# VectorE's sums of one weight tile interleaved with the quantising passes of the tile before it

## The edit

In the pair loop and in the projection loop VectorE's instructions are put in another order, so that those of the sums (tile j+2, or db+2) alternate with the passes of the tile before. `quantise` is split into `over`, `scaled` and `signed`. Pairs get four `A` buffers, two for each parity of j; the projection's sums read two buffers `As` of their own, and ScalarE fills `As` and `A` by turns. silu and square share a buffer, `acc` and `ost` become single, and the last scale step of a tile loses a copy.

```diff
@@ s_unit, ScalarE's absolute
-            return (A[u % 2], W[(j + 1) % 4], 2048 * x, 8, 256, j % 2,
+            return (A[x if j % 2 else 2 + x], W[(j + 1) % 4], 2048 * x, 8, 256,
...
-                if u >= 2:
+                if 2 <= u < 8 * NPQ or u >= 8 * NPQ + 2 * NPAIR:
                     e.wait_ge(S["af"], u - 1)
+                elif u >= 8 * NPQ + 4:
+                    e.wait_ge(S["af"], u - 3)
@@ VectorE, pairs
             for j in range(NPAIR + 1):
                 if j >= 1:
                     gate(j - 1, 1)
-                if 4 <= j + 1 < NPAIR:
-                    scale_pair(j + 1)
-                    quantise(unit_of_pair(j + 1, 0))
-                    quantise(unit_of_pair(j + 1, 1))
-                if j < NPAIR:
-                    gate(j, 0)
-                if 4 <= j + 2 < NPAIR:
-                    reduce_pair(j + 2)
+                q, u = 4 <= j + 1 < NPAIR, unit_of_pair(j + 1, 0)
+                s = 4 <= j + 2 < NPAIR
+                if q:
+                    scale_pair(j + 1)
+                    over(u)
+                if s:
+                    sum_pair(j + 2, 0)      # A of unit 0, waits for its absolute
+                if q:
+                    over(u + 1)
+                if s:
+                    sum_pair(j + 2, 1)      # A of unit 1, waits for its absolute
+                if q:
+                    scaled(u)
+                if s:
+                    sum_pair(j + 2, 2)
+                if j < NPAIR:
+                    gate(j, 0)
+                if q:
+                    scaled(u + 1)
+                if s:
+                    sum_pair(j + 2, 3)
+                if q:
+                    signed(u)
+                if s:
+                    sum_pair(j + 2, 4)
+                if q:
+                    signed(u + 1)
@@ ScalarE, projection
-            for t in range(NPQ, 16):
-                for x in range(8):
-                    absolute(unit_of_db(t, x))
+            def absolute_sum(t, x):
+                m = 4 * (t - NPQ) + x
+                unit_loaded(e, unit_of_db(t, 0))
+                if m >= 2:
+                    e.wait_ge(S["sf"], m - 1)
+                e.activation(As[x % 2][:, :],
+                             WP[t % 3][:, 2048 * x:2048 * x + 2048], AF.Abs,
+                             scale=2.0).then_inc(S["sb"], 1)
+            for db in range(15):
+                for x in range(4):
+                    if NPQ <= db + 2 < 16:
+                        absolute_sum(db + 2, x)
+                    if NPQ <= db + 1 < 16:
+                        absolute(unit_of_db(db + 1, x))
@@ VectorE, projection
             for db in range(17):
                 if db >= 1:
                     evict_p(db - 1)
-                if NPQ <= db + 1 < 16:
-                    for x in range(4, 8):
-                        quantise(unit_of_db(db + 1, x))
-                if NPQ <= db + 2 < 16:
-                    reduce_db(db + 2)
-                    e.wait_ge(S["scl"], NPAIR + db + 3)
+                q, s = NPQ <= db + 1 < 16, NPQ <= db + 2 < 16
+                if q:
+                    e.wait_ge(S["scl"], NPAIR + db + 2)
+                for x in range(4):
+                    u = unit_of_db(db + 1, x)
+                    if q:
+                        over(u)
+                    if s:
+                        sum_db(db + 2, 3 * x)
+                    if q:
+                        scaled(u)
+                    if s and x < 3:
+                        sum_db(db + 2, 3 * x + 1)
+                    if q:
+                        signed(u)
+                    if s:
+                        sum_db(db + 2, min(3 * x + 2, 10))
```

More of the change, by code:

```diff
@@ L93, in unit_of_db @@
 def unit_of_db(t, x):
-    return 8 * t + x if t < NPQ else 8 * NPQ + 2 * NPAIR + 8 * (t - NPQ) + x
+    return 8 * t + x if t < NPQ else 8 * NPQ + 2 * NPAIR + 4 * (t - NPQ) + x
 def build_nc():
@@ L134, in at @@
         return nc.alloc_sbuf_tensor_at(name, [128, cols], dt, offset=o)
-    mask = at("mask_sb", 256, BF16)
     ones = at("ones_sb", 128, BF16)
     bd = at("bd_sb", 128, F32)
-    idb = at("idb_sb", 128, BF16)
     bq = at("bq_sb", 8, F32)
@@ L146, in build_nc @@
     eps_rms = at("eps_rms", 1, F32)
-    st6 = [at("st6_%d" % i, 24, F32) for i in range(2)]
-    mv = [at("mv_%d" % i, 2, F32) for i in range(2)]
-    lnc = [at("lnc_%d" % i, 4, F32) for i in range(2)]
     Mn = at("Mn", 24, F32)
@@ L190, in build_nc @@
     W = [at("W_%d" % i, 4096, BF16, o=R0 + 8 * i * KB) for i in range(4)]
[L191 to L194, removed]
+    A = [at("A_%d" % i, 2048, BF16, o=o)
+         for i, o in enumerate((R0 + 32 * KB, R0 + 36 * KB, H0 + 124 * KB,
+                                R0 + 42 * KB))]
+    As = [at("As_%d" % i, 2048, BF16, o=R0 + o * KB)
+          for i, o in enumerate((4, 28))]
+    ss_ = [at("ss_%d" % i, 512, BF16, o=R0 + (40 + i) * KB) for i in range(2)]
+    E0 = R0 + 44 * KB
+    mask = at("mask_sb", 256, BF16, o=E0)
+    idb = at("idb_sb", 128, BF16, o=E0 + 512)
+    st6 = [at("st6_%d" % i, 24, F32, o=E0 + 768 + 96 * i) for i in range(2)]
+    mv = [at("mv_%d" % i, 2, F32, o=E0 + 960 + 32 * i) for i in range(2)]
+    lnc = [at("lnc_%d" % i, 4, F32, o=E0 + 1024 + 32 * i) for i in range(2)]
     WP = [at("WP_0", 8192, BF16, o=R0 + 8 * KB),
@@ L197, in build_nc @@
           at("WP_2", 8192, BF16, o=X0 + 16 * KB)]
-    acc = [at("acc_%d" % i, TQ, F32, o=R0 + 4 * i * KB) for i in range(2)]
-    ost = [at("ost_%d" % i, TQ, F32, o=R0 + (24 + 4 * i) * KB)
-           for i in range(2)]
+    acc = at("acc", TQ, F32, o=R0)
+    ost = at("ost", TQ, F32, o=R0 + 24 * KB)
     inv = at("inv", TQ, F32, o=R0 + 40 * KB)
-    assert R0 + 44 * KB <= SB
+    assert R0 + 46 * KB <= SB
     PS = nc.alloc_psum_tensor("PS", [128, 4096], F32)
@@ L236, in s_unit @@
             j, x = u2 // 2, u2 % 2
-            return (A[u % 2], W[(j + 1) % 4], 2048 * x, 8, 256, j % 2,
-                    4 * NPQ + u2)
-        t, x = NPQ + (u2 - 2 * NPAIR) // 8, u2 % 4
+            return (A[x if j % 2 else 2 + x], W[(j + 1) % 4], 2048 * x, 8, 256,
+                    j % 2, 4 * NPQ + u2)
+        t, x = NPQ + (u2 - 2 * NPAIR) // 4, u2 % 4
         return (A[u % 2], WP[t % 3], 2048 * x, 16, 128, t % 2,
@@ L245, in build_nc @@
               "ex", "es", "dv", "nm", "f_mm", "f_ev", "o_mm", "o_ev", "tr", "rs", "rp", "ss", "scl",
-              "ab", "qd", "af", "gu_mm", "si", "hm", "sqr", "sum_mm", "inv_a",
+              "ab", "ov", "qd", "af", "gu_mm", "si", "hm", "sqr", "sum_mm", "inv_a",
               "inv_v", "p_mm", "p_ev", "p_out", "pq_st0", "pq_st1"]
@@ L258, in build_nc @@
              + ["wp_ld%d" % i for i in range(3)]
-             + ["ac_ld%d" % i for i in range(2)]
-             + ["out_st%d" % i for i in range(2)])
+             + ["ac_ld", "out_st", "sb", "sf"])
     with contextlib.ExitStack() as stack:
@@ L273, in build_nc @@
                                      group("ac_st", 2), group("wp_ld", 3))
-        ac_ld, out_st, pq_st = (group("ac_ld", 2), group("out_st", 2),
-                                group("pq_st", 2))
+        ac_ld, out_st, pq_st = S["ac_ld"], S["out_st"], group("pq_st", 2)
         block = stack.enter_context(nc.Block())
@@ L286, in unit_loaded @@
             else:
-                t = NPQ + (u - 8 * NPQ - 2 * NPAIR) // 8
+                t = NPQ + (u - 8 * NPQ - 2 * NPAIR) // 4
                 e.wait_ge(wp_ld[t % 3], 16 * (t // 3 + 1))
@@ L334, in _ @@
             e.wait_ge(S["gu_mm"], 2 * NPAIR)
-            for db in range(2):
-                e.dma_start(out=acc[db][:, :], in_=accd[db, :, :]
-                            ).then_inc(ac_ld[db], 16)
+            e.dma_start(out=acc[:, :], in_=accd[0, :, :]).then_inc(ac_ld, 16)
             for db in range(16):
                 e.wait_ge(S["p_out"], db + 1)
[L340 to L346, removed]
+                e.dma_start(out=out_d[db, :, :], in_=ost[:, :]
+                            ).then_inc(out_st, 16)
+                if db + 1 < 16:
+                    e.dma_start(out=acc[:, :], in_=accd[db + 1, :, :]
+                                ).then_inc(ac_ld, 16)
+            e.wait_ge(out_st, 16 * 16)
         @block.gpsimd
@@ L576, in silu @@
                 if n >= 2:
-                    e.wait_ge(S["hm"], n - 1)
-                e.activation(sl[hf][:, :], bank(gb(hf)), AF.Silu
+                    e.wait_ge(S["sum_mm"], n - 1)
+                e.activation(ss_[hf][:, :], bank(gb(hf)), AF.Silu
                              ).then_inc(S["si"], 1)
@@ L583, in square @@
                 e.wait_ge(S["hm"], n + 1)
-                if n >= 2:
-                    e.wait_ge(S["sum_mm"], n - 1)
-                e.activation(sq[hf][:, :],
+                e.activation(ss_[hf][:, :],
                              Hb[:, j * TQ + hf * 512:j * TQ + hf * 512 + 512],
@@ L652, in _, with scale_view, over, scaled @@
                             ).then_inc(S["bq_set"], 1)
-            def quantise(u):
```

(151 more changed lines are left out.)

## The computation

```python
def ternary_quant(w, g=64):
    w = w.astype(bfloat16); w_g = w.reshape(-1, g)
    scale = clip(mean(abs(w_g), -1, keepdims=True), 1e-08, None)
    q = clip(round(w_g / scale), -1, 1)
    return (q * scale).reshape(w.shape)
xn = layernorm(x)                                  # x: (4, 2048, 2048)
gu = xn @ ternary_quant(w_gate_up).T               # w_gate_up: (16384, 2048)
gate, up = split(gu, 2)
h = silu(gate) * up
ffn = rms_norm(h) @ ternary_quant(w_proj).T        # w_proj: (2048, 8192)
out = x + attention(xn) + ffn
```

## Baseline

| what | value |
|---|---|
| time, median of 3 | 2406.55 us (2406.35 to 2408.75) |
| profiled execution | 2404.69 us; span of its slowest core 2403.1 us |
| TensorE busy / VectorE busy / ScalarE busy | 94% / 73% / 44% of the span |
| VectorE busy in 1200 to 1800 us (pairs) | 529.2 of 600 us, TensorE 581.3 us |
| VectorE busy in 2100 to 2200 us (projection) | 88.2 of 100 us, TensorE 94.6 us |
| TensorE's waits from 1020 us on: scale matmul for VectorE's sums `RS` | 27.5 us, 57 times |
| the same: projection matmul for the signed weight `WP` | 20.6 us, 10 times |
| one `gate`, `Hb<-sl,PS` | 0.68 us |
| the short sums of a pair, `Tr<-Tr` 512 and `RS<-Tr` 256 columns | 0.69 and 0.42 us |
| evicting one projection tile, two VectorE instructions | 1.23 us each |

### Profiler output for the unedited kernel

How to read it: one execution, slowest core, us unless ns; L and a number is a source line. 1 busy time by engine, 2 the same in 40 slices (tenths; PEclk the granted TensorE clock), 3 DMA queues, 4 the chain that set the end, 5 groups by cost and what they waited for, 6 DMA issues and landing times.

```text
span 2403.1 us, 31432 instructions; the slowest of 8 cores (2388.0 to 2403.1 us)
## 1 busy us (share of the span) xinstructions
PE 2251.6 (94%) x10432; PEld 1024.4 (43%) x10432; DVE 1758.7 (73%) x2356; ACT 1059.0 (44%) x1205; POOL 73.8 (3%) x143
## 2 busy tenths in 40 slices
PE   5999999999997879999999999999999999999998
PEld 2444444444443334444444444444444444444443
DVE  5557675665657346688888888888888638888884
ACT  4699554554545201343433333344343224444441
POOL 0000000000000000000000000000000000000000
PEclk9999999999998889999999999999999999999999
DMA  7964454636443795433333434333333145544430
GB/s 219 195 125 114 76 101 79 120 75 115 92 92 74 137 226 137 76 65 70 69 71 70 71 70 71 70 66 66 66 69 70 53 140 118 123 105 101 101 84 35
DMA packets 186876, 232.95 MB, mean 97 GB/s; under 512 B 158048, under 2 KB 158304, under 8 KB 173664
## 3 DMA queue, kind: packets, MB, share of 16 engines
q0 software_dynamic: 20016, 136.32, 31.7%
q1 hardware_dynamic: 164400, 77.85, 12.5%
q10 hardware_dynamic: 2304, 16.78, 2.1%
HBM read 300.12 MB, written 23.07 MB: 134 GB/s over the span
## 4 chain that ended last, share of the span: by engine, by line
DVE 42%; PE 32%; issue 11%; ACT 7%; DMA 6%; DVEq 1%; ACTq 0%; SPq 0%; POOLq 0%
DVE A L661 9%; DVE A L659 9%; PE PS L911 8%; PE PS L1012 7%; ACT A L468 6%; PE PS L977 4%; DVE W L664 3%; DVE Tr L712 3%; DVE Tr L715 3%; PE PS L1056 3%; PE PS L968 2%; PE PS L1087 2%; DVE Tr L685 2%; DVE Tr L682 2%; PE PS L943 2%
## 5 line engine op out<-in xcount | busy, mean ns | idle before, releaser
L1056 PE MATMUL PS<-XT,W 128*128 128x512 bf16 x4096 | 914.6, 379 | 0.0
L1056 PEld LDWEIGHTS PS<-XT,W 128*128 128x128 bf16 x4096 | 400.9, 98 | 477.5
L1087 PE MATMUL PS<-Hb,WP 128*128 128x512 bf16 x2048 | 450.5, 383 | 20.6 <-DVE WP L664 20.6
L468 ACT ACTIVATE A<-W 128x2048 bf16<-128x2048 bf16 x128 | 244.6, 1911 | 433.5 <-DVE W L664 418.2
L1087 PEld LDWEIGHTS PS<-Hb,WP 128*128 128x128 bf16 x2048 | 201.3, 99 | 269.6 <-issue 34.2
L468 ACT ACTIVATE A<-WP 128x2048 bf16<-128x2048 bf16 x104 | 197.3, 1910 | 237.6 <-DVE WP L664 163.9
L541 ACT ACTIVATE P<-PS,Mn 128x1024 bf16<-128x1024 f32 (+1 forms) x192 | 173.2, 902 | 193.1 <-DVE Mn L790 184.0
L911 PE MATMUL PS<-XT,Wk 128*128 128x512 bf16 x1024 | 237.0, 386 | 4.7 <-ACT QO L505 4.7
L661 DVE TENSOR_TENSOR A<-A,sc 128x2048 bf16<-128x2048 bf16 x180 | 220.6, 1225 | 19.1 <-DVE A L659 0.5
L790 DVE TENSOR_REDUCE Mn<-PS 128x1 f32<-128x1024 f32 (+1 forms) x192 | 183.8, 957 | 68.3 <-PE PS L943 55.1
L659 DVE TENSOR_TENSOR A<-A,sc 128x2048 bf16<-128x2048 bf16 x180 | 219.9, 1222 | 11.8 <-DVE sc L728 11.8
(11 more groups left out here) (89 smaller groups left out, 1838.9 us busy)
## 6 DMA issues: line engine op xcount, KB each, us to landing
W<-wgu POOLq DMA_DIRECT2D x64, 1024.0 KB, 8.1
WP<-wp POOLq DMA_DIRECT2D x13, 2048.0 KB, 13.4
xf<-x_kv ACTq DMA_DIRECT2D x16, 1024.0 KB, 6.5
Wv_sb<-Wv POOLq DMA_DIRECT2D x16, 512.0 KB, 13.8
Wk<-Wk POOLq DMA_DIRECT2D x16, 512.0 KB, 5.9
xr<-xres SPq DMA_DIRECT2D x16, 512.0 KB, 6.2
accd<-ast SPq DMA_DIRECT2D x16, 512.0 KB, 5.2
acc<-accd SPq DMA_DIRECT2D x16, 512.0 KB, 4.0
```

Of the source, the lines that this page charges most:

```text
L468: e.activation(a[:, :], w[:, c:c + 2048], AF.Abs, scale=2.0).then_inc(S["ab"], 1)
L1056: ii = e.matmul(bank(gb(hf) + gu), w[:, k * 256 + gu * 128:k * 256 + gu * 128 + 128], XT4[:, 0, k, hf * 512:hf * 512 + 512], start=(k == 0 ...
L1087: ii = e.matmul(bank(pb(db) + hf), WP[db % 3][:, c * 128:(c + 1) * 128], Hb[:, c * TQ + hf * 512:c * TQ + hf * 512 + 512], start=(c == 0), ...
```

## A guess before measuring

The prediction took TensorE and VectorE together to bound the kernel in the pairs. It summed 2406.5 + 215 (pairs) + 58 (projection) = 2680 us and predicted 2678 us, range 2635 to 2720.

## Measured

The kernel now needs 15.9% more time.

| | before | after |
|---|---|---|
| time, median of 4 | 2407.65 us (2406.35 to 2410.94) | 2793.5 us (2792.04 to 2796.88) |
| ratio, 95% interval | | 1.1593 [1.1577, 1.1609], slower |
| span of the slowest core | 2403.1 us (core 5) | 2790.5 us (core 7) |
| its start to the first gate/up matmul | 943.8 us | 952.9 us |
| gate/up pairs, to the last half's last start | 943.8 to 1923.1, 979.3 us | 952.9 to 2232.4, 1279.5 us |

The stages are cut at the first and last starts of the gate/up and the projection matmuls. Of the 387.4 us between the two spans, the pairs have 300, the projection 78 and what stands before the pairs 9.

The account below looks back on a forecast made before the run.

Parts of the forecast that it names:

- The way to the other side: Pairs and projection: ScalarE's order lets absolutes run ahead, no sum waits, about 2375 us; faster was given chance 0.03.
- Alternating takes out the bubbles between dependent VectorE instructions: Pairs: an independent instruction starts 1.14 us after its predecessor; gain at most half a microsecond a pair, some 27 us.
- The second step of the sums starts 8.65 us after the scale matmul: Pairs: it waits for an absolute behind silu(j,0), done at 8.5 us; passes behind it end at 17.1 us.
- Only then may TensorE begin half (j+1,0): Pairs: TensorE waits for the last pass, then eight matmuls take 1.75 us; period near 19.0 us, 3.65 longer.
- The pairs lose 215 us: Pairs: the period, 3.65 us longer, over 59 pairs adds 215 us.
- In the projection the load of tile db+2 stands ahead of the passes of tile db+1: Projection: absolutes and passes wait behind a late load; two tiles take about 70.7 us against 61, about +58 us.
- The forecast's own terms, 42.5 and 28 us: Projection: 42.5 us from db-1's end through passes and sums, against 28 of matmuls; the next round takes 28.
- Nothing elsewhere: Before the pairs: the forecast sum added only the pairs' 215 us and the projection's 58 us.

## Looking back

### Why the prediction was right on the direction and the mechanism, and wrong on the size

2678 us was forecast, with 2635 to 2720 as the range, and 2793.5 us was measured. The main cause of the slow-down is one place in the order of two engines, where an addition on VectorE stands ahead of work that was ready and waits for ScalarE. In the pairs VectorE's second step of the sums of pair j+2 was put ahead of most passes of pair j+1, but it reads an absolute which ScalarE has behind silu(j,0), and that waits for TensorE's half (j,0). VectorE stood still 3.7 us a pair, TensorE then 3.24 us for the signed weight, and a pair took 20.48 us for 15.37. With that one absolute moved ahead of the silu, and VectorE's new order left as it was, the kernel took 2470.11 us: 323 of the 386 us were gone. What was left is nearly all the projection's, where the same thing happens with a load. The way to the other side, that no sum would wait and the time be about 2375 us, did not come: the addition waited in every pair.

- *Alternating takes out the bubbles between dependent VectorE instructions and could win about half a microsecond a pair, some 27 us.* The size came near, the mechanism is not shown alone. With the absolute moved ahead, a pair takes 15.01 us and the pairs 22 us less than before, and instructions that stood 1.33 us apart stand 1.14 apart; but a wait of VectorE for an absolute, 0.45 us a pair before, is gone as well, and no run tells the two apart. In the kernel as changed the gain is buried.
- *The second step of the sums starts 8.65 us after the scale matmul, the last pass ends at 17.1 us.* Right: 8.53 and 16.97 us in the timeline. The Trainium skill says of ScalarE and VectorE that they are "strict FIFO" (Perfetto Trace Analysis, Tensor Engine Instruction). The trace agrees: the pass behind the addition had its data, and it started only 1.15 us after the addition, which had itself waited 3.70 us.
- *"Only then may TensorE begin half (j+1,0), and eight matmuls later, 1.75 us, the next scale matmul: a period near 19.0 us."* This is the step that failed. The eight matmuls took 3.36 us, because TensorE, having stood still, was granted 0.50 of its clock (1.2 of 2.4 GHz) for them. The price is 1.61 us a pair, 59 times, 95 us. It was shown by giving TensorE 14 useless matmuls in each of these waits: the granted clock stayed at 1.00, the eight took 1.73 us, and a pair 18.80 us. The kernel took 2698.16 us in its one execution, 95 less. That this is the same figure is in part luck: the pairs gave 87 of it, because the useless matmuls cost time in four pairs without such a wait, and the rest lies in stages that also differ by as much between cores. The Trainium skill (TensorE: Matmul & The Clock Gate, The HAM clock gate) names these two levels, 1.2 and 2.4 GHz, and says that they are set by how busy the engine has been; the trace agrees, with 0.50 in the eight matmuls behind the wait and 1.00 in the rest of the pair.
- *The pairs lose 215 us.* They lost 300 (979.3 to 1279.5 us). The difference of 85 is that clock, 95, less some 8 because the steps up to the last pass took 0.13 us a pair less than counted.
- *In the projection the load of tile db+2 stands ahead of the passes of tile db+1, two tiles take 70.7 us for 61, +58 us.* The mechanism is right, the size low: 71.9 to 74.0 us, and +78 us on the slowest core (+68 to +72 on most others). The forecast's own terms, 42.5 and 28 us, give 70.5 and not 70.7, which changes nothing. The tile behind the wait took 30.3 us (2555.48 to 2585.8 in the chain of waits), where the next, at full clock, took 27.6 between two issues; that is 2.7 us, six times, 16 us, and again the clock: 0.50 in the first 3.4 us after the wait. This is read from the trace; no run kept the clock up there. With the loads cut to an eighth, the wait of 13.9 to 16.7 us fell to about 4 and the projection by 72 us.
- *Nothing elsewhere: the sum has no term for what stands before the pairs.* Missed. The first three projection tiles are quantised during the query projection, and there too the passes were regrouped: two units compared, two scaled, two signed, on two buffers. ScalarE, which also evicts the queries, then waits for a signed pass before it can write the next absolute. The first score matmul starts 11 to 16 us later on every core. When the pairs begin, the slowest cores of the two kernels are 9 us apart. That figure is rough: the cores of one execution begin their pairs up to 15 us apart, and in the run with the short loads, which is the same up to there, the slowest core began them at 962.9 us and not 952.9. This term is read from the traces; no run took it alone.

The account: 2678 us, plus 85 in the pairs, 20 in the projection and 9 ahead of the pairs, is 2792 us, against 2793.5 measured. The clock adds about 110 us of that, 95 in the pairs, which a run shows, and some 15 in the projection, which is read from the trace.

That the clock falls in a wait could have been read before. The slice row of the page before shows a clock of 8 tenths in places and the projection a mean of 0.97 to 0.98, where TensorE waited just 2 us a tile: after one such wait of 1.97 us the clock was 0.50 from 2095 to 2097 us. Timeline and a window of the kernel before, core 5:

```profile
2094.08 6.16 PE L1087 MATMUL PS<-Hb,WP 128*128 128x512 bf16 x20 [1.97 <-DVE WP L664]
```

```profile
2095.00:2097.00 2.00, 2.00 (x6) 0.64 (x5) 0.99 (x1) 2.00 (x2) 0.00 (x0) 0.50 0.77 164
```

In the last row the clock is the third figure from the end. The sum counted matmuls behind a wait at the pace of those in the middle of a stretch.

### What to carry to other kernels

When instructions of one engine are interleaved, look up for each moved one where its producer stands in the *other* engine's program order, and what stands ahead of it there. A step that is a bubble filler in one order is a dam in another, because everything ready behind it waits too; moving the producer (here one absolute, 323 us) can be worth far more than moving the consumer. The same goes for a load that can only begin late: its consumers belong behind the work that is ready, as they stand in the kernel before, which has 477 us in the projection for 555. No run here moved them back alone.

A wait that makes TensorE stand still can cost more than its length: here 3.24 us of waiting cost 1.6 us more in the matmuls behind it.

### What the runs showed of the hardware

- Adding 882 matmuls made the kernel 95 us faster. They fill waits of 3.24 us and keep the granted clock at 1.00, where it was 0.50 in the matmuls behind the wait.
- The clock can fall behind a wait shorter than that of the pairs: in the kernel before, a wait of 1.97 us was followed by a granted 0.50 about a microsecond after work had begun again, while the waits of half a microsecond for the pairs' sums left it at 1.00.
- On VectorE an independent instruction of 1.22 us starts 1.14 us after its predecessor, one that waits for its predecessor's result 1.33 us after it (1607.33, 1608.47 and 1609.80 us in the timeline of before, whose third line is this):

```profile
1609.80 1.23 DVE L661 TENSOR_TENSOR A<-A,sc 128x2048 bf16<-128x2048 bf16 x1
```
